# A graph network of four layers: the first inputs' normalisation and the degree scaling are spread over other engines

### Which function is being tuned?

```python
h = jnp.maximum(_layernorm(x, axis=-1), 0.0)
x = x + _L0_gnn_ref(h, adj, ...)      # relu((adj @ h) @ W_msg.T + b), then a GRU cell
h = jnp.maximum(_layernorm(x, axis=-1), 0.0)
x = x + _L1_gnn_ref(h, adj, ...)      # attention: two products with adj.T
h = jnp.maximum(_layernorm(x, axis=-1), 0.0)
x = x + _L2_gnn_ref(h, adj, weight)   # graph convolution, scaled by the degrees
h = jnp.maximum(_layernorm(x, axis=-1), 0.0)
x = x + _L3_gnn_ref(h, adj, W)        # hyperbolic layer
...
# in _L2_gnn_ref
deg = jnp.sum(adj + jnp.eye(n), axis=1)
d_inv_sqrt = (deg + 1e-08) ** (-0.5)
support = d_inv_sqrt[:, None] * adj_hat * d_inv_sqrt[None, :]
out = jnp.matmul(jnp.matmul(support, x), weight)
return jax.nn.relu(out)
```

### Which lines change?

The inputs arrive in five DMA groups (1, 2, 2, 2 and 1 groups of nodes). VectorE takes the moments of one arrival at a time and makes the bias of the normalisation, GpSimd takes one power per arrival, and ScalarE normalises with ReLU in one activation for each 128 x 128 piece, just ahead of src_hi. The eviction of the transposed hidden states into nat_b goes from ScalarE to VectorE. At the start of layer two's last group VectorE sums the partial degrees with one reduction and adds the constants; GpSimd takes the powers of eight columns at a time, in four steps; ScalarE scales the sources, those of seven groups at the odd blocks from 15 on, and the eighth group's at the start of layer three, behind its normalisation. VectorE's last group of layer two is now written out behind the loop.

```diff
+        ARRIVALS = [(0, 1), (1, 3), (3, 5), (5, 7), (7, 8)]
+
+        def arrival(k):
+            return (k + 1) // 2
...
+            def scale_source(k):
+
+                act.wait_ge(dinv_ready, k // 2 + 1)
+                act.wait_ge(ln_done, 2 * GROUPS + k + 1)
+                for b in range(k * B, (k + 1) * B):
+                    last = nc.scalar.activation(nat_b[:, b, :], nat_b[:, b, :], ACT.Copy, scale=dinv[:, b:b + 1])
+                last.then_inc(scaled_src, 1)
...
+                    scale_source(e)
...
+            def first_norm(k):
+
+                act.wait_ge(x_nbias, arrival(k) + 1)
+                for b in range(k * B, (k + 1) * B):
+                    last = nc.scalar.activation(nat_a[:, b, :], x_all[:, b, :], ACT.Relu, bias=nbias_x[:, b:b + 1], scale=rstd_x[:, b:b + 1])
+                last.then_inc(ln_done, 1)
...
+                    if p == L1 and isinstance(g, int) and g == GROUPS - 1 and jb > 14 and jb % 2:
+                        if jb < 15 + 2 * (GROUPS - 1):
+                            scale_source((jb - 15) // 2)
...
+                        first_norm(jb // B + 1)
                         source_hi(p, jb // B + 1)
...
-                    if first and jb in H0_AT:
-                        k = H0_AT.index(jb)
-                        act.wait_ge(h0_ps, k + 1)
-                        nc.scalar.activation(nat_b[:, k * B:(k + 1) * B, :], nodes((e0, e1)[k % 2]), ACT.Copy).then_inc(h0_t, 1)
-
+
+            first_norm(0)
...
+                    if p == L1 and jb == 0 and isinstance(g, int) and g == GROUPS - 1:
+
+                        dve.wait_ge(row_summed, (GROUPS - 1) * BLOCKS)
+                        dve.wait_ge(last_summed, GROUPS * B)
+                        nc.vector.tensor_reduce(rowsum[:, :], deg_part[:, :, :], AX.X, ALU.add)
+                        dve.drain()
+                        nc.vector.tensor_scalar(dinv[:, :], rowsum[:, :], 1.0, DEG_EPS, ALU.add, ALU.add).then_inc(deg_ready, 1)
...
-                    if p == L0 and first and jb % B == 0 and jb // B + 1 < GROUPS:
-
-                        layer0_norm(jb // B + 1)
-                        if jb // B + 2 < GROUPS:
-                            layer0_stats(jb // B + 2)
+                    if p == L0 and first and jb in (0, 2 * B, 3 * B):
+                        first_moments((0, 2 * B, 3 * B).index(jb) + 2)
+                    if p == L0 and first and jb in (2, 2 * B + 2, 3 * B + 2):
+                        first_bias((2, 2 * B + 2, 3 * B + 2).index(jb) + 2)
+                    if p == L0 and first and jb in H0_AT:
+                        k = H0_AT.index(jb)
+                        dve.wait_ge(h0_ps, k + 1)
+                        nc.vector.tensor_copy(nat_b[:, k * B:(k + 1) * B, :], nodes((e0, e1)[k % 2])).then_inc(h0_t, 1)
...
-            def layer0_stats(k):
-                dve.wait_ge(x_in[(k + 1) // 2], 16 if k in (0, GROUPS - 1) else 32)
-                stats(k, lambda b: x_all[:, k * B + b, :])
-
-            def layer0_norm(k):
-                normalise(k, lambda b: x_all[:, k * B + b, :], nat_a[:, k * B:(k + 1) * B, :], k)
-
-            layer0_stats(0)
-            layer0_norm(0)
-            layer0_stats(1)
-            passes(dve, body)
+            def first_moments(i):
+
+                lo, hi = ARRIVALS[i]
+                dve.wait_ge(x_in[i], 16 * (hi - lo))
+                for k in range(lo, hi):
+                    for b in range(B):
+                        nc.vector.bn_stats(st6[:, b, :], x_all[:, k * B + b, :])
+                    dve.drain()
+                    for b in range(B):
+                        nc.vector.bn_aggr(mv_x[:, k * B + b, :], st6[:, b, :])
+                    dve.drain()
+                blk = slice(lo * B, hi * B)
+                nc.vector.tensor_scalar(var_x[:, blk], mv_x[:, blk, 1], LN_EPS, None, ALU.add).then_inc(x_moments, 1)
+
+            def first_bias(i):
+
+                blk = slice(ARRIVALS[i][0] * B, ARRIVALS[i][1] * B)
+                dve.wait_ge(x_rstd, i + 1)
+                nc.vector.scalar_tensor_tensor(nbias_x[:, blk], mv_x[:, blk, 0], -1.0, rstd_x[:, blk], ALU.mult, ALU.mult).then_inc(x_nbias, 1)
+
+            first_moments(0)
+            first_bias(0)
+            first_moments(1)
+            first_bias(1)
+            passes(dve, body, apart=True)
...
-            def scale_source(k):
-
-                blk = slice(k * B, (k + 1) * B)
-                pool.wait_ge(ln_done, 2 * GROUPS + k + 1)
-                g_.tensor_tensor(nat_b[:, blk, :], nat_b[:, blk, :], wide(dinv[:, blk]), ALU.mult).then_inc(scaled_src, 1)
...
+            def first_rstd(i):
+                blk = slice(ARRIVALS[i][0] * B, ARRIVALS[i][1] * B)
+                pool.wait_ge(x_moments, i + 1)
+                g_.tensor_tensor(rstd_x[:, blk], var_x[:, blk], mhalf[:, blk], ALU.pow).then_inc(x_rstd, 1)
+
+            first_rstd(0)
+            first_rstd(1)
             split(L0, 0, chain)
-            layer_rstd(1, chain)
             for k in range(TILES):
                 whole(0, k * B)
-                if k + 2 < GROUPS:
-                    layer_rstd(k + 2, chain)
+                if k in (0, 2, 3):
+                    first_rstd((0, 2, 3).index(k) + 2)
                 if k + 1 < GROUPS:
                     split(L0, k + 1, chain)
...
-            def inv_sqrt_degree(k):
-
-                blk = slice(k * B, (k + 1) * B)
-                chain(g_.tensor_scalar(dinv[:, blk], rowsum[:, blk], 1.0, DEG_EPS, ALU.add, ALU.add))
-                chain(g_.tensor_tensor(dinv[:, blk], dinv[:, blk], mhalf[:, 0:B], ALU.pow))
-                scale_source(k)
...
-                if jb == 0:
-                    pool.wait_ge(row_summed, last * BLOCKS)
-                    pool.wait_ge(last_summed, GROUPS * B)
-                    chain(g_.tensor_tensor(rowsum[:, :], deg_part[:, :, 0], deg_part[:, :, 1], ALU.add))
-                    for i in range(2, TILES):
-                        chain(g_.tensor_tensor(rowsum[:, :], rowsum[:, :], deg_part[:, :, i], ALU.add))
-                else:
-                    inv_sqrt_degree(jb // B - 1)
+                if jb < 4 * B:
+
+                    blk = slice(2 * jb, 2 * jb + 2 * B)
+                    pool.wait_ge(deg_ready, 1)
+                    g_.tensor_tensor(dinv[:, blk], dinv[:, blk], mhalf[:, blk], ALU.pow).then_inc(dinv_ready, 1)
...
-            inv_sqrt_degree(last)
```

More of the change, by code:

```diff
@@ L89, in adjacency_stack @@
         mv = sb("mv", [P, B, 2])
+        mv_x = sb("mv_x", [P, BLOCKS, 2])
+        var_x = sb("var_x", [P, BLOCKS])
+        rstd_x = sb("rstd_x", [P, BLOCKS])
+        nbias_x = sb("nbias_x", [P, BLOCKS])
         rstd = sb("rstd", [P, B])
@@ L178, in adjacency_stack @@
         src_ready, hi_split = sem("src_ready"), sem("hi_split")
+        x_moments, x_rstd, x_nbias = sem("x_moments"), sem("x_rstd"), sem("x_nbias")
         h0_ps, h0_t = sem("h0_ps"), sem("h0_t")
@@ L196, in adjacency_stack @@
         scaled_src = sem("scaled_src")
+        deg_ready, dinv_ready = sem("deg_ready"), sem("dinv_ready")
         block = ctx.enter_context(nc.Block())
@@ L551, in tail1_norm @@
             def tail1_norm(e):
-                act.wait_ge(ln_rstd, 2 * GROUPS + e + 1)
+                act.wait_ge(ln_rstd, GROUPS + e + 1)
                 for b in range(B):
@@ L738, in _, with stats @@
         def _(dve):
-            def stats(c, src):
+            def stats(src):
                 for b in range(B):
@@ L746, in stats, with normalise @@
                 last.then_inc(ln_mv, 1)
-            def normalise(c, src, dst, n):
+            def normalise(c, n=None):
                 dve.wait_ge(ln_rstd, c + 1)
                 for b in range(B):
-                    last = nc.vector.tensor_scalar(h_new[:, b, :], src(b), mv[:, b, 0:1], rstd[:, b:b + 1], ALU.subtract, ALU.mult)
+                    last = nc.vector.tensor_scalar(h_new[:, b, :], x_new[:, b, :], mv[:, b, 0:1], rstd[:, b:b + 1], ALU.subtract, ALU.mult)
                 last.then_inc(ln_scaled, 1)
-                dve.wait_ge(ln_scaled, n + 1)
-                nc.vector.tensor_scalar(dst, h_new[:, :, :], 0.0, None, ALU.max).then_inc(ln_done, 1)
+                dve.wait_ge(ln_scaled, (c if n is None else n) + 1)
+                nc.vector.tensor_scalar(h_new[:, :, :], h_new[:, :, :], 0.0, None, ALU.max).then_inc(ln_done, 1)
             def tail0(e, jb):
@@ L786, in tail0 @@
                     dve.wait_ge(xnew_ready, e + 1)
-                    stats(GROUPS + e, lambda b: x_new[:, b, :])
+                    stats(lambda b: x_new[:, b, :])
                 if due("norm", e, jb):
-                    normalise(GROUPS + e, lambda b: x_new[:, b, :], h_new[:, :, :], GROUPS + e)
+                    normalise(e)
                 if due("att_src", e, jb):
@@ L803, in tail1_new @@
                 dve.wait_ge(xnew_ready, GROUPS + e + 1)
-                stats(2 * GROUPS + e, lambda b: x_new[:, b, :])
+                stats(lambda b: x_new[:, b, :])
```

(22 more changed lines are left out.)

### Where does the old version spend its time?

The page is one execution under the profiler, slowest core; times in us unless marked ns, Lnnn a source line. Parts: engine busy times, 40 slices in busy tenths (PEclk is TensorE's granted clock), DMA queues, the critical chain, the costliest instruction groups (busy, mean ns, idle before and its releaser), DMA issues. The chain is left out here.

```text
span 1296.4 us, 19478 instructions
## 1 busy us (share of the span) xinstructions
PE 1207.9 (93%) x5388; PEld 693.8 (54%) x5388; DVE 860.3 (66%) x1706; ACT 687.6 (53%) x1589; POOL 399.9 (31%) x372
## 2 busy tenths in 40 slices
PE   5799999999998899999999889999999999999995
PEld 4677777777777333333333346666665544444442
DVE  6756656656656989999999945666666444444442
ACT  3576666666667546565564134555555534444442
POOL 4644435444434222333233872111123100000000
PEclk8899999999999999999999999999999999999998
DMA  9699999999999557666676558888877677766761
GB/s 336 232 317 347 345 342 348 349 339 339 344 344 348 184 171 232 204 197 194 209 226 198 191 173 294 295 294 297 296 283 273 226 256 245 236 240 236 251 236 47
DMA packets 115531, 340.74 MB, mean 263 GB/s; under 512 B 7728, under 2 KB 17200, under 8 KB 99120
## 3 DMA queue, kind: packets, MB, share of 16 engines
q1 hardware_dynamic: 108672, 337.67, 75.9%
q10 hardware_dynamic: 6832, 2.76, 0.8%
HBM read 271.19 MB, written 69.21 MB: 263 GB/s over the span
## 5 line engine op out<-in xcount | busy, mean ns | idle before, releaser
L1026 DVE TENSOR_TENSOR t_lo<-t_ps,t_hi 128x512 fp32r<-128x512 f32 x256 | 172.0, 687 | 147.0 <-ACT t_hi L715 146.7
L446 PE MATMUL acc_ps<-att_p,nat_a 128*128 128x512 f32 x512 | 241.3, 607 | 25.5 <-POOL att_p L1161 16.0
L981 DVE TENSOR_TENSOR t_lo<-ring,t_hi 128x1024 fp32r<-128x1024 f32 x128 | 161.9, 1266 | 132.3 <-ACT t_hi L652 127.0
L1136 POOL TENSOR_TENSOR t_out<-t_hi,t_lo 128x512 f32<-128x512 f32 x128 | 167.1, 1308 | 194.7 <-DVE t_lo L1026 187.5
L652 ACT ACTIVATE t_hi<-ring 128x1024 fp32r<-128x1024 f32 x128 | 135.0, 1055 | 135.8 <-DMA ring<-kept 135.8
L446 PEld LDWEIGHTS acc_ps<-att_p,nat_a 128*128 128x128 f32 x512 | 90.5, 189 | 170.0 <-issue 126.8
L715 ACT ACTIVATE t_hi<-t_ps 128x512 fp32r<-128x512 f32 x256 | 149.3, 605 | 35.8 <-PE t_ps L483 33.6
L483 PE MATMUL t_ps<-ident,ring 128*128 128x128 f32 x1024 | 156.8, 278 | 8.5 <-DMA ring<-in_adj_dram 8.5
L483 PEld LDWEIGHTS t_ps<-ident,ring 128*128 128x128 f32 x1024 | 130.6, 143 | 42.7 <-issue 9.4
L1017 DVE SCALAR_TENSOR_TENSOR att_w<-t_ps,exp_ms,ring 128x512 f32<-128x512 f32 x224 | 153.1, 740 | 0.0
L1161 POOL TENSOR_TENSOR att_p<-att_w,ring 128x512 f32<-128x512 f32 x64 | 85.4, 1334 | 206.9 <-DVE att_w L1017 196.0
(11 more groups left out here) (169 smaller groups left out, 1551.6 us busy)
## 6 DMA issues: line engine op xcount, KB each, us to landing
ring<-in_adj_dram SPq DMA_DIRECT2D x128, 1024.0 KB, 6.0
ring<-kept SPq DMA_DIRECT2D x128, 1024.0 KB, 4.8
kept<-t_out SPq DMA_DIRECT2D x128, 512.0 KB, 8.0
x_all<-in_x_dram SPq DMA_DIRECT2D x8, 256.0 KB, 9.0
out_dram<-x_new ACTq DMA_DIRECT2D x8, 256.0 KB, 5.5
w_nat<-in_L_gnn_W_ih_dram ACTq DMA_DIRECT2D x1, 192.0 KB, 5.7
w_nat<-in_L_gnn_W_hh_dram ACTq DMA_DIRECT2D x1, 192.0 KB, 6.6
w_nat<-in_L_gnn_W_msg_dram ACTq DMA_DIRECT2D x1, 64.0 KB, 2.8
```

The costliest lines, as they stand in the source:

```text
L446: nc.tensor.matmul(acc_ps[:, :], nat_a[:, jb, :], att_p[:, jb % PBUFS, :], start=jb == 0, stop=jb == BLOCKS - 1).then_inc(att_mm, 1)
L981: nc.vector.tensor_tensor(split_slot(t_lo2, t_lo, k), ring[:, k % SLOTS, 2:B, :], split_slot(t_hi2, t_hi, k).bitcast(F32), ALU.subtract).t ...
L1026: nc.vector.tensor_tensor(t_lo[:, jb % LAG, :], t_ps[jb % LAG][:, :], t_hi[:, jb % LAG, :].bitcast(F32), ALU.subtract).then_inc(lo_ready, 1)
L1136: g_.tensor_tensor(t_out[:, k % 2, jb % B, :], t_hi[:, jb % LAG, :].bitcast(F32), t_lo[:, jb % LAG, :].bitcast(F32), ALU.add).then_inc(hal ...
```

### How long did it take before?

| | |
|---|---|
| time, median of 3 (range) | 1298.16 us (1297.28 to 1299.05) |
| profiled execution: time, span | 1298.2 us, 1296.4 us |
| busy: PE, DVE, ACT, POOL | 93%, 66%, 53%, 31% of the span |
| mean granted clock of TensorE | 0.989 of full speed |
| DMA | 340.74 MB, mean 263 GB/s |

### What was predicted before the run?

The prediction took VectorE's serial work to bound layer one's first group and GpSimd's late products layer two's last; 7.5 + 6.5 - 1 = 13 us off 1298.2 gave 1285 us, range 1278 to 1293.

### What happened to the run time?

The edit saved 1.0% of the run time.

The changed kernel took 1285.36 us (median of 4 runs, 1283.47 to 1285.78), the kernel before 1298.61 us beside it (median of 4). The ratio is 0.9899 with a 95% interval of 0.9886 to 0.9913, so 13 us or 1.0% faster. The profiled execution's span went from 1296.4 to 1283.6 us.

The account below looks back on a forecast made before the run.

Parts of the forecast that it names:

- VectorE's serial work sets the first group: Layer one's first eight tiles: VectorE serialises t_lo, normalisation and statistics, with two normalisations one tile, 7.46 us, apart.
- 7.5 us gained in the first group: Layer one's first eight tiles: normalising on ScalarE instead of VectorE was counted to gain 7.5 us.
- 9 us of missing DMA rate: Layer one's first group, 44 to 74 us: 239 GB/s against 344, a whole deficit by bandwidth of 9 us.
- The start is delayed by 2 us: Start of layer one: the second pair of inputs' moments come before the first t_lo and delay it about 2 us.
- 6.5 us in layer two's last group: Layer two's last group: four wider powers and scaling on ScalarE relieve GpSimd, gaining 6.5 us; TensorE idles 7.4 us there.
- About 1 us given back in layer three: Layer three's first tiles: four scalings of 0.48 us stand ahead of a split on ScalarE, losing about 1 us.
- ScalarE becomes the limit of the first group: Rival, layer one's first group: normalisation ahead of evictions makes tiles exceed 7.46 us; about 1303 us, chance of slower 0.04.
- 7.5 + 6.5 - 1: Whole kernel: gains in layer one's first group and layer two's last, less layer three's loss, 13 us in sum.

### Why was the prediction right, and what its cause left out?

**Main cause.** The gain is 13 us of 1298.6, and it lies in two places that add up. With the change to the first normalisation alone the kernel came to a ratio of 0.9924 (0.9903 to 0.9945), with the change to the degrees and the scaling alone to 0.9973 (0.9962 to 0.9984); their product, 0.9897, lies within the interval of the whole change's 0.9899. Three quarters come from layer one's first group of tiles. There VectorE made the normalised inputs between two t_lo (the low parts of the transposed tiles) and was busy for 6.3 to 6.8 us of each tile of 7.5 to 7.7 us. With the normalisation on ScalarE it is busy for 3.7 to 5.0 us, and these tiles take 5.1 to 6.3 us. With the normalisation put back on VectorE, and all else as changed, the whole gain was lost (1303.07 us, ratio 1.0038).

The order of ScalarE's queue is the second part of the cause. It held the copy src_hi of freshly normalised inputs ahead of the evictions that VectorE's next t_lo and TensorE's next work needed, and each engine takes its work in order: ScalarE stood 24.6 us between 14 and 74 us waiting for the normalised inputs. In the tile that prepares the weights this cost most. Shifting only ScalarE's src_hi two blocks later in the kernel before, with no work moved at all, gave a ratio of 0.9936 (0.9920 to 0.9952), 8.3 us. The Trainium skill, "Perfetto Trace Analysis", section "Tensor Engine Instruction (MATMUL, LD_WEIGHTS)", says that ScalarE, VectorE and GpSimd run strictly first in, first out; these waits agree with it.

**"VectorE's serial work sets the first group": right for the plain tiles, and it left out the longest one.** The prediction took VectorE's serial work as the limit, because two of its normalisations stood 7.46 us apart. From the second src_hi to the last the kernel before took 49.8 us for six tiles and the changed kernel 37.6 us. Of these 12.2 us, 9.7 lie in the five plain tiles (37.9 to 28.2 us), mostly as the prediction said: VectorE was busy for 90% of the first three and 82% of the last two. The other 2.5 us lie in the tile in which the weights are prepared: 11.9 us in the kernel before, 9.4 us after the change. VectorE was busy for only 6.3 of those 11.9 us. TensorE stood there 5.27 us waiting for the transposed weights, whose eviction came behind the wait for the normalised inputs in ScalarE's queue, and its mean granted clock in that tile was 0.71. With src_hi two blocks later this tile took 7.2 us like all others, and VectorE was busy for 29.6 of 30 us. The prediction had read two tiles and not the row of seven, so it saw neither this tile nor that a mere change of order would give a gain that is not told apart from that of moving the work.

**"7.5 us gained in the first group": 8.3 us.** The prediction took 9 us of missing DMA rate and about 2 us of a later start, and rounded up. The traces show 8.3 us by the end of the last but one group of layer two; the run with this part alone gave 9.9 us (7.1 to 12.6), an interval that holds both. The bound by bandwidth was sound: the DMA engines were to rise from 239 GB/s between 44 and 74 us to about 344, and they moved 340 with a share of 1.00.

**"The start is delayed by 2 us": 3.8 us.** The first t_lo came at 16.64 us instead of 12.81. The second pair of inputs adds 1.4 us of moments. Behind them VectorE waits 1.76 us for the power of eight columns, and its bias operation takes 1.21 us, and in the kernel before neither stood ahead of the first t_lo. The power and the bias were not in the sum. With the second arrival's moments taken one group of nodes at a time and its bias behind the first t_lo, the first t_lo came at 13.00 us and the ratio was 0.9878 (0.9856 to 0.9899) against 0.9899 for the change. The intervals overlap, so a gain of 2.7 us is likely but not shown.

**"6.5 us in layer two's last group": 5.3 us.** The group fell from 46.3 to 41.0 us, and TensorE's idle time ahead of the products from 7.4 to 2.2 us. The mechanism is the predicted one, GpSimd's late share of the products, but the prediction counted 6.5 of the 7.4 us of idle time as gained. What remained stands in two waits, 1.0 us for GpSimd's product and 1.1 us for VectorE's, at 720 and 722 us. Of the 5.3 us the scaling's move gave 2.2 us (with it back on GpSimd the group took 43.1 us), the rest belongs to the row sums and the powers. Which of these two counts more was not tried.

**"About 1 us given back in layer three": 0.9 us.** ScalarE's scaling of the last sources (1.28 us for four) stands ahead of a split there, and TensorE then waits for t_lo. From the end of layer two's last group to layer three's first product with its weights it is 31.4 us, against 30.5 us in the kernel before. With the scaling on GpSimd that stretch is 0.9 us shorter too, so the scaling's move brings 1.3 us in all, too little for the measured totals to show (0.9907 against 0.9899, intervals overlapping).

**"ScalarE becomes the limit of the first group", the way to 1303 us: near, but without the loss.** In the last two plain tiles ScalarE was busy for 5.31 of 5.45 us, with hardly any room left, while TensorE was busy throughout and the DMA engines were at 337 to 373 GB/s. But 5.45 us is under the 7.46 us of before; only the tile with the weights took longer than that, 9.4 us.

**The sum was close in part by luck.** The prediction's 7.5 + 6.5 - 1 stand against 8.3 + 5.3 - 0.9 = 12.7 us in the traces: 0.8 us too little in the first place and 1.2 us too much in the second cancel. Within the first place, too, the delay of the start was counted 1.8 us too small, while the tiles became shorter by more than the 9 us of the estimate: 12.2 us from the second src_hi to the last.

### What carries over to other kernels?

Before work is moved off an engine that seems to set the pace, add up that engine's busy time tile by tile, not over a window: here VectorE filled 90% of a plain tile and 53% of the longest one. Where it is well under a tile's length, look for two in-order queues that wait for each other, and try a later place for the one consumer that waits. Here one changed block number gave 8.3 us where moving the work gave 9.9, and the intervals overlap. Where a stage runs at the memory's rate, compare the bytes moved after its start: in five kernels they gave the time at layer two's end to within 2 us.

### What did the runs show of the hardware?

Small operations of VectorE and GpSimd were stretched by a neighbour's. In the kernel after VectorE's bias operation with two SBUF inputs (128 x 8) took 1.21 us beside GpSimd's src_lo, and 0.16 us (128 x 4) when GpSimd had nothing:

```profile
7.12 0.16 DVE L1104 SCALAR_TENSOR_TENSOR nbias_x<-mv_x,rstd_x 128x4 f32<-128x4 f32 x1 [1.21 <-POOL rstd_x L1188]
...
15.43 1.26 POOL L1150 TENSOR_TENSOR src_lo<-nat_a,src_hi 128x512 fp32r<-128x512 f32 x1
15.51 1.21 DVE L1104 SCALAR_TENSOR_TENSOR nbias_x<-mv_x,rstd_x 128x8 f32<-128x8 f32 x1 [1.76 <-POOL rstd_x L1188]
```

Both end within 0.1 us of each other (16.69 and 16.72). The size is not the reason: where the second arrival was taken one group at a time, a bias of 128 x 4 beside src_lo took 1.21 us too.

```profile
13.97 1.26 POOL L1151 TENSOR_TENSOR src_lo<-nat_a,src_hi 128x512 fp32r<-128x512 f32 x1
14.04 1.21 DVE L1106 SCALAR_TENSOR_TENSOR nbias_x<-mv_x,rstd_x 128x4 f32<-128x4 f32 x1 [0.35 <-POOL rstd_x L1189]
```

The reverse stands in the kernel before: a power of 1.04 us took 2.66 us when VectorE's product of two SBUF inputs started just behind it.

```profile
728.82 2.66 POOL L1168 TENSOR_TENSOR dinv<-dinv,mhalf 128x4 f32<-128x4 f32 x1
```

```profile
728.85 1.75 DVE L1045 TENSOR_TENSOR att_p<-att_w,ring 128x1536 f32<-128x1536 f32 x1
```

The Trainium skill, "SBUF — State Buffer", section "Who interferes with whom", says that a VectorE instruction with two SBUF inputs contends with a GpSimd instruction that reads SBUF, and that the port pair they share is an exclusive lock. The first pair agrees with it to 0.1 us. In the second the delay (2.66 - 1.04 = 1.6 us) is about the 1.75 us of VectorE's operation, though by the records GpSimd's power started 0.03 us ahead of it.
